# Norms of q by squares in SBUF and products with ones, and a new order of work at both ends of a gated delta-rule block

### Which function is being tuned?

```
x: [2, 512, 256]; 16 heads of q, 4 of k and v, all 128 wide
qkv = silu(causal_conv4(x @ qkv_w.T));  q, k, v = split(qkv)
q = q * rsqrt(sum(q*q) + 1e-6) * 128**-0.5;  k = k * rsqrt(sum(k*k) + 1e-6)
alpha = exp(log_sigmoid(x @ gk_w.T) / 16);  beta = sigmoid(x @ b_w.T)
for every token t, batch and head:
    S = S * alpha_t
    S = S + outer(k_t, (v_t - k_t @ S) * beta_t)
    o_t = q_t @ S
o = o * rsqrt(mean(o*o) + 1e-5) * out_norm_w * silu(x @ g_w.T)
x = layernorm(x + o @ o_w.T)
out = layernorm(x + (silu(x @ w_gate.T) * (x @ w_up.T)) @ w_down.T)
```

### What was edited?

The norms: before, TensorE transposed q into a PSUM bank (`T0`, `T1`), and ScalarE squared it there by heads, with an accumulated sum. After, ScalarE squares all of q in SBUF in one instruction at the end of the step that builds it, and TensorE multiplies each square tile by one column of ones into four columns of a bank (`N0`, `N1`), which ScalarE scales into `eps8`.

The ends: the gate product of step 0 moves into the first build; the splits of x for chunks 1 to 3 move from VectorE to ScalarE and GpSimd; three taps of the first build come after its substitution; in the last step the layer norm's scaling and the first feed-forward split come after `join_w(1)`; in the feed-forward loop the last o is scaled, turned and projected two blocks later.

```diff
-FILL = ["k", "v", "q0", "T0", "G", "T1", "K", ...]
+FILL = ["k", "v", "q0", "N0", "G", "N1", "K", ...]
@@ TensorE
-                def turn_q(b):
-                    bank = claim(f"T{b}", chain, build)
-                    silu_done.wait(pe, chain, 3)
+                def sum_q(b):
+                    bank = claim(f"N{b}", chain, build)
+                    qsq_done.wait(pe, chain, 1)
                     for h in range(GRP):
-                        last = pe.transpose(bank[:, h * P:(h + 1) * P], qT[p][:, h, b], ident)
-                    last.then_inc(q_turned.sem, 1)
+                        last = mm(bank[:, h:h + 1], lhsT=qsq[:, h, b], rhs=ones[:, 0:1], start=True, stop=True)
+                    last.then_inc(q_summed.sem, 1)
...
                     sum_decays()
+                    project_gate(0, 0)
+                    taps_done.wait(pe, 0, TILES - 1)
+                    project_gate(0, 1)
...
-                    for b in range(B):
-                        bank = claim(f"g{b}", chain, build)
...
+                    for b in range(B if chain else 0):
+                        claim(f"g{b}", chain, build)
+                        project_gate(chain, b)
...
-                if i == 5:
+                if i == 7:
                     for b in range(B):
                         o_done.wait(pe, LAST, b + 1)
                         turn_o(LAST, b, bankH[b])
-                if i == 8:
+                if i == 10:
                     project_out(LAST, 0)
                     project_out(LAST, 1)
@@ ScalarE
+            def square_q(step):
+                silu_done.wait(act, step, 3)
+                q_summed.wait(act, step - 1, 2)
+                fn(qsq[:], qT[step % 2], ACT.Square).then_inc(qsq_done.sem, 1)
+
+            def high_x(c):
+                if c == 1:
+                    act.wait_ge(ld_x, 16)
+                    act.wait_ge(xh_ready, 1)
+                fn(xb_hi[:, c], x_T[:, :, :, c * P:c * P + XW], ACT.Copy).then_inc(xh_ready, 1)
...
-                def square_q(b):
-                    q_turned.wait(act, chain, b + 1)
-                    eps_done.wait(act, last_step, 1)
-                    bank = fill[FILL.index(f"T{b}") % 3]
-                    for h in range(GRP):
-                        last = fn(bank[:, h * P:(h + 1) * P], bank[:, h * P:(h + 1) * P], ACT.Square, accum_out=qss[:, b, h:h + 1])
-                    last.then_inc(qss_done.sem, 1)
+                def keep_eps(b):
+                    q_summed.wait(act, chain, b + 1)
+                    var_done.wait(act, last_step, 1)
+                    fn(eps8[:, b * GRP:(b + 1) * GRP], fill[FILL.index(f"N{b}") % 3][:, 0:GRP], ACT.Copy,
+                       scale=4 * EPS_O * D, bias=EPS_K * 4 * EPS_O * D).then_inc(eps_done.sem, 1)
...
                 if build is not None:
+                    square_q(build)
                     exp_rows(build, 1)
@@ VectorE
-                if finish and chain - 2 >= STEPS - NC:
+                if finish and build is not None and chain - 2 >= STEPS - NC:
                     norm1_scale(chain - 2)
+                if run:
+                    join_w(1)
                 if chain == LAST:
+                    norm1_scale(chain - 2)
                     ff_low(0)
-                if run:
-                    join_w(1)
-                    if chain == LAST:
-                        ff_low(1)
+                    ff_low(1)
...
-                    taps(9)
+                    taps(9 if run else 6)
...
-                if run and build is not None and build + 1 < NC:
-                    split_x(build + 1)
...
                 if chain is None:
+                    taps(3)
                     silu(qT[0][:, 0:2], 2, 2, 2)
@@ GpSimd
+            def low_x(c):
+                pool.wait_ge(xh_ready, c + 1)
+                pool.wait_ge(xb_ready, c)
+                tt(out=xb_lo[:, c], in0=x_T[:, :, :, c * P:c * P + XW], in1=xb_hi[:, c], op=ALU.subtract).then_inc(xb_ready, 1)
```

More of the change, by code:

```diff
@@ L58 @@
 MASKED = -1e30
-FILL = ["k", "v", "q0", "T0", "G", "T1", "K", "q1", "q2", "q3", "QK0", "QK1", "KS0", "KS1", "O0", "g0", "g1", "V"]
+FILL = ["k", "v", "q0", "N0", "G", "N1", "K", "q1", "q2", "q3", "QK0", "QK1", "KS0", "KS1", "O0", "g0", "g1", "V"]
 BUILD = {"k", "v", "q0", "q1", "q2", "q3", "G", "K", "V"}
@@ L67 @@
                         ("q3", 2), ("q2", 3), ("q3", 3)]
-CHAIN = {"T0", "T1", "QK0", "QK1", "KS0", "KS1", "g0", "g1"}
+CHAIN = {"N0", "N1", "QK0", "QK1", "KS0", "KS1", "g0", "g1"}
 CH = ["k", "v", "q0", "q1", "q2", "q3"]
@@ L194, in build_program @@
         eps8 = sb("eps8", GRP * B)
-        qss = sb("qss", B, GRP)
+        qsq = sb("qsq", GRP, B, P)
         ssum = sb("ssum", 2, B, GRP)
@@ L280, in build_program @@
             sig(n, 1) for n in ("w_hi_done", "w_lo_done", "wg_hi_done", "wg_lo_done"))
-        proj_ready, k_turned, v_turned, gram_ready, q_turned, spread_ready = (
-            sig("proj_ready", 6), sig("k_turned", 1, LAST_C), sig("v_turned", 1), sig("gram_ready", 1), sig("q_turned", 2),
+        proj_ready, k_turned, v_turned, gram_ready, q_summed, spread_ready = (
+            sig("proj_ready", 6), sig("k_turned", 1, LAST_C), sig("v_turned", 1), sig("gram_ready", 1), sig("q_summed", 2),
             sig("spread_ready", 2))
@@ L293, in build_program @@
             sig("tap0_done", 6), sig("tanh_done", 3), sig("ktok_done", 1, LAST_C), sig("coef_done", 2))
-        qss_done, dexp_done, gtanh_done, hn_copied, ht_done = (
-            sig("qss_done", 2), sig("dexp_done", 2), sig("gtanh_done", 2), sig("hn_copied", 3), sig("ht_done", 2))
+        qsq_done, dexp_done, gtanh_done, hn_copied, ht_done = (
+            sig("qsq_done", 1), sig("dexp_done", 2), sig("gtanh_done", 2), sig("hn_copied", 3), sig("ht_done", 2))
         dl_done, qs_done, ot_done, osq_done = sig("dl_done", 2), sig("qs_done", 2, FIRST_C), sig("ot_done", 2), sig("osq_done", 2)
@@ L303, in build_program @@
         eps_done, w_done, tts_done, pt_done = (
-            sig("eps_done", 1), sig("w_done", 6), sig("tts_done", 2), sig("pt_done", 2))
+            sig("eps_done", 2), sig("w_done", 6), sig("tts_done", 2), sig("pt_done", 2))
         z_prod, z_done = sig("z_prod", B * BLK), sig("z_done", B * BLK)
@@ L323, in consumed @@
                 "QK": [(pt_done, chain, b + 1)],
-                "T": [(qss_done, chain, b + 1)], "K": [(ktok_done, build, 1)], "V": [(v_done, build, 1)],
+                "N": [(eps_done, chain, b + 1)], "K": [(ktok_done, build, 1)], "V": [(v_done, build, 1)],
                 "G": [(gm_done, build, 2)],
@@ L334, in kinds @@
             if chain is not None:
-                used |= CHAIN - ({"KS0", "KS1"} if not stateful(chain) else set())
+                used |= CHAIN - ({"KS0", "KS1"} if not stateful(chain) else set()) - ({"g0", "g1"} if chain == 0 else set())
                 used |= FINISH if chain > 0 else set()
@@ L345, in conv_bank, with gate_bank @@
             if step == 0 and tile in ("q2", "q3"):
-                return bankH[int(tile[1]) - 2]
+                return bankH[3 - int(tile[1])]
             return fill[FILL.index(tile) % 3]
+        def gate_bank(step, b):
+            return (bankO, bankH[1])[b] if step == 0 else fill[FILL.index(f"g{b}") % 3]
         def schedule(emit):
@@ L506, in project, with project_gate @@
                 last.then_inc(proj_ready.sem, 1)
+            def project_gate(step, b):
+                c, bank = chunk(step), gate_bank(step, b)
+                wg_hi_done.wait(pe, group(step), 1)
+                parts = [(x[:, c, k, b, HALO:], wg_hi[:, k]) for x in (xb_hi, xb_lo) for k in range(KT)]
+                for n, (x, w) in enumerate(parts):
+                    mm(bank[:], lhsT=x, rhs=w, start=n == 0, stop=False)
+                wg_lo_done.wait(pe, group(step), 1)
+                for k in range(KT):
+                    last = mm(bank[:], lhsT=xb_hi[:, c, k, b, HALO:], rhs=wg_lo[:, k], start=False, stop=k == KT - 1)
+                last.then_inc(g_ready.sem, 1)
             def turn_o(step, b, bank):
@@ L599, in join_h @@
                             o_done.wait(pe, last_step, lv + 1)
+                        elif lv == 1:
+                            gate_done.wait(pe, 0, B)
                     for b in range(B):
@@ L658, in emit @@
                 if run:
-                    turn_q(0)
+                    sum_q(0)
                     join_h(0)
@@ L669, in emit @@
                 if run:
-                    turn_q(1)
+                    sum_q(1)
                 if build is not None and keeps_state(build):
@@ L769, in emit @@
                     project_out(last_step, 0)
+                if nxt is not None and chain == 0:
+                    project("q0", nxt, build)
                 if build is not None:
                     turn_h(0, build)
-                if nxt is not None:
+                if nxt is not None and chain != 0:
                     project("q0", nxt, build)
@@ L793, in sum_decays @@
                 coef_done.wait(pe, 0, 1)
```

(79 more changed lines are left out.)

### What did one profiled run look like?

One profiled execution on the slowest core, in us unless ns is written; L12 is line 12 of the kernel. 1 busy time (PEld: TensorE's weight loads), 2 busy tenths in 40 slices (PEclk: granted clock), 3 DMA queues, 4 the chain that ended last, 5 costly groups with the idle time before them and its releaser, 6 DMA issues.

```text
span 623.6 us, 15536 instructions
## 1 busy us (share of the span) xinstructions
PE 575.4 (92%) x5073; PEld 475.1 (76%) x5073; DVE 529.0 (85%) x2040; ACT 443.7 (71%) x1526; POOL 307.1 (49%) x376
## 2 busy tenths in 40 slices
PE   6567899999999999999999999999999987999995
PEld 6556778787878787878787878787878764999995
DVE  3898999999989999989899999998999977546554
ACT  3447698988786989887869898868698895552331
POOL 2535453836474548364745483657454531243332
PEclk9878999999999999999999999999999997999998
DMA  7332020102120201021302010101010140000000
GB/s 235 129 71 73 2 66 10 30 14 67 26 66 11 69 9 32 10 69 24 68 11 73 5 36 7 25 19 40 6 36 6 22 190 1 1 2 17 2 19 34
DMA packets 15536, 25.43 MB, mean 41 GB/s; under 512 B 4704, under 2 KB 9184, under 8 KB 15072
## 3 DMA queue, kind: packets, MB, share of 16 engines
q1 hardware_dynamic: 15456, 24.44, 14.2%
HBM read 21.75 MB, written 1.11 MB: 37 GB/s over the span
## 4 chain that ended last, share of the span: by engine, by line
PE 51%; DVE 35%; ACT 5%; issue 4%; DMA 2%; POOL 1%; SPq 0%; POOLq 0%; DVEq 0%; ACTq 0%
PE bank L505 7%; DVE conv L1269 6%; DVE zprod L1307 6%; PE bank L827 6%; DVE zsub L1311 5%; PE bank L701 4%; PE bank L524 4%; PE bank L843 3%; PE bank L640 3%; DVE qT L1276 3%; PE bank L745 3%; DVE R L1392 3%; PE bank L708 2%; ACT bank L1018 2%; DVE gated L1425 2%
## 5 line engine op out<-in xcount | busy, mean ns | idle before, releaser
L1269 DVE SCALAR_TENSOR_TENSOR conv<-bank,w_conv,conv 128x256 f32<-128x256 f32 x288 | 125.2, 479 | 15.1 <-ACT conv L887 13.1
L1665 POOL TENSOR_TENSOR HF<-zsub,cst 128x256 f32<-128x256 f32 x32 | 22.4, 721 | 157.0 <-DVE zsub L1311 148.9
L1307 DVE TENSOR_TENSOR zprod<-sub,zsub 128x20 f32<-128x20 f32 (+15 forms) x512 | 76.3, 191 | 0.0
L1311 DVE TENSOR_REDUCE zsub<-zprod 128x4 f32<-128x20 f32 (+15 forms) x512 | 74.8, 189 | 0.0
L887 ACT ACTIVATE conv<-bank,w_conv 128x256 f32<-128x256 f32 x96 | 44.5, 469 | 36.5 <-PE bank L505 29.1
L505 PE MATMUL bank<-xb_hi,w_hi 128*128 128x262 f32 x192 | 64.2, 334 | 5.8 <-ACT bank L1018 4.9
L524 PE MATMUL bank<-wo,OT 128*128 128x256 f32 x256 | 61.6, 385 | 0.0
L505 PE MATMUL bank<-xb_lo,w_hi 128*128 128x262 f32 x192 | 56.2, 293 | 0.0
L505 PE MATMUL bank<-xb_hi,w_lo 128*128 128x262 f32 x192 | 55.8, 291 | 0.0
L1640 POOL TENSOR_TENSOR HT<-HF,DT 128x512 f32<-128x512 f32 x32 | 40.1, 1272 | 30.4 <-ACT HF L1009 27.0
L1600 POOL TENSOR_TENSOR sub<-coef 128x256 f32<-128x256 f32 (+1 forms) x64 | 54.0, 863 | 0.0
(11 more groups left out here) (178 smaller groups left out, 1828.9 us busy)
## 6 DMA issues: line engine op xcount, KB each, us to landing
DT<-cum_rows SPq DMA_DIRECT2D x16, 512.0 KB, 5.0
w_raw<-wqkvT SPq DMA_DIRECT2D x3, 768.0 KB, 4.7
wg_raw<-wgT SPq DMA_DIRECT2D x4, 512.0 KB, 3.9
wo<-owT SPq DMA_DIRECT2D x4, 512.0 KB, 4.1
gx<-gram SPq DMA_DIRECT2D x16, 64.0 KB, 2.1
x_res<-xtok SPq DMA_DIRECT2D x2, 512.0 KB, 6.0
ff_all<-wgateT SPq DMA_DIRECT2D x1, 1024.0 KB, 4.8
ff_all<-wupT SPq DMA_DIRECT2D x1, 1024.0 KB, 6.8
```

Source lines behind the costliest of these rows:

```text
L1269: stt(out=conv[:, m], in0=view[:, :, HALO - i:XW - i], scalar=w_conv[:, bj * TILES + m, TAPS - 1 - i:TAPS - i], in1=conv[:, m], op0=ALU.mu ...
L1307: tt(out=zprod[:, b, :, 0:t + 1], in0=sub[:, b, :, t, 0:t + 1], in1=zsub[:, b, :, 0:t + 1], op=ALU.mult).then_inc(z_prod.sem, 1)
L1311: nc.vector.tensor_reduce(zsub[:, b, :, t + 1], zprod[:, b, :, 0:t + 1], AX.X, ALU.add)\
```

### What were the times without the change?

| | |
|---|---|
| median of 3 runs | 626.44 us (625.39 to 628.03) |
| profiled execution | 625.44 us, span 623.6 us |
| TensorE matmul busy | 575.4 us, 92% |
| VectorE busy | 529.0 us, 85% |
| ScalarE busy | 443.7 us, 71% |
| GpSimd busy | 307.1 us, 49% |
| chain that ended last | PE 51%, DVE 35%, ACT 5%, issue 4%, DMA 2% |
| busy tenths of PE in 40 slices | 6567899999999999999999999999999987999995 |
| busy tenths of DVE in 40 slices | 3898999999989999989899999998999977546554 |
| ScalarE squares of q (L1018), 128 of them | 34.0 us busy |

### What did the forecast say?

TensorE was taken to bound the kernel through the steps, VectorE close behind. Gains of 4.9 + 1 + 4 + 3.5 + 1 = 14.4 us, less 2 us for nearly full VectorE, gave 12.4 us: 614.0 us, range 607.5 to 620.5.

### Faster or slower?

New time over old: 1.0163, so slower.

| | before | after |
|---|---|---|
| median | 627.15 us (625.39 to 628.03, 4 runs) | 635.88 us (634.52 to 636.95, 4 runs) |
| ratio to before | | 1.0163, interval 1.0138 to 1.0189 |
| span of the profiled execution | 623.6 us | 635.1 us |
| TensorE busy | 575.4 us | 595.7 us |
| VectorE busy | 529.0 us | 530.8 us |

What follows compares the result with a forecast made beforehand.

Steps and rivals of the forecast that it cites:

- no change for TensorE: Norms, each step: eight one-column fp32 products estimated at about 0.9 us, replacing two transposes of q at 0.88 us.
- The reverse case: Norms: one-column products cost as much as 128-column ones, 0.91 us more in each of sixteen steps, 14.6 us, about 629 us.
- The waits for ScalarE's squares, 4.9 us in all: Norms: ScalarE loses eight squares and accumulator reads, projections stop waiting for the bank it squares in; 4.9 us gained.
- the 1 us counted for VectorE's earlier first product: Each step: VectorE's taps get their first product earlier; 1 us gained in all.
- 4 us were counted: Last step: split and normalization moved behind the W copy TensorE awaits 3.2 us, two blocks of squares gone; 4 us gained.
- The first steps' 3.5 us: Start: step 0's gate (2.79 us) moves into TensorE's idle time, VectorE loses three x splits (1.13 us each); 3.5 us together.
- was to gain 1 us: Feed-forward loop: turning the last o later spares the loop about 1 us.

### Why was the prediction wrong?

The change was forecast to bring the kernel down to 614 us (607.5 to 620.5); it took 635.88 us against 627.15 before.

The main cause: the products of q's squares with one column of ones cost TensorE its clock. The profile shows the granted clock at 1.0 from 63 to 517 us before the change, and in the same steps after it four falls to 0.5, 17.1 us in all. Each step multiplies two batches of squares, and each fall came 0.1 to 1.2 us after the second batch had begun. `v_tok` is a tile that VectorE writes once in each of the sixteen builds; the twelve intervals between its fourth and its last writing take 7.4 us longer, 7.2 of it in the four intervals with a fall. With the same products made 64 columns wide the falls in these steps are gone, these intervals take 373.0 us in place of 379.8, and the kernel takes 628.8 us in place of 635.9; with 128 columns it takes 629.8 us, though TensorE is given more to do. With transposes and squares on PSUM as before, and only the new order at the ends, it takes 622.7 us. So the norms cost 13.2 us; 7.1 of them go with the products of 64 columns (in the profiled executions 6.8 us in these middle steps and 3.4 behind them, less 2.1 us lost ahead of them), and the cause of the other 6.1 us stays open.

Step by step:

- The prediction said that the new products would be "no change for TensorE". This is the step that failed, and it failed twice. Their time was mis-sized: both batches take 1.58 us a step where the transposes took 0.88, and 0.9 us had been estimated, as if one column saved half of a 128-column pass. A pass takes 0.099 us with one column, 0.105 with 64 and 0.111 with 128, so the columns hardly matter; the load of 128x128 weights ahead of each is the same in all three (median 0.192 us, overlapping its neighbours). This is the smaller error: four steps at full clock took 124.42 us after and 124.40 before. The larger one is a term that the sum left at nothing without saying so: it took the clock as given, and the falls of the clock cost about 7 us in the middle steps.
- The reverse case named in the prediction (products as dear as those of 128 columns, 629 us) had the right part of the kernel and the wrong mechanism. Its condition nearly came true, 1.58 us a step against 1.79, and at full clock the steps took no longer for it. With products that wide the kernel is faster than with narrow ones.
- The waits for ScalarE's squares, 4.9 us in all, did go, and 18.7 us of ScalarE's busy time with them. They bought nothing that shows, nor did the 1 us counted for VectorE's earlier first product: at full clock a step takes as long as before. That the longer products took the place of the waits is likely, but was not tried.
- For the last step 4 us were counted, for the wait for the W copy and two blocks of squares. With the ends alone this step takes 4.1 us less up to the feed-forward loop (31.45 against 35.51 us), but the agreement is in part luck. The wait fell from 3.2 to 0.6 us, as forecast. The rest, 1.5 us, is what the clock can account for: it was at half for 6.8 us of this step before and not at all with the ends alone, and four passes of q by k took 3.54 us then and 1.98 us here. That half-clock stretch began at 517.1 us, during the wait for the W copy; whether the wait caused it was not tried. In the whole change the step takes 1.9 us more than before (37.45 us), with 13.7 us at half clock.
- The first steps' 3.5 us didn't come: the fourth `v_tok` is 2.6 us later, 2.45 with the ends alone. The start of the substitution did move from 29.57 to 26.15 us, but a GpSimd split now lies beside it and holds VectorE for over 2 us, and three taps moved behind it; `v_tok` of the first build comes at 38.77 us against 38.63. In the next steps the clock was at half from 71.0 us for 10.2 us with the ends alone, where before it was at half from 56.3 us for 6.8 us. Whether this makes the 2.45 us is open.
- The feed-forward loop was to gain 1 us and gained 0.4 (82.35 against 82.75 us).
- Not settled: what the norms cost in the last step. Behind the last `v_tok` the kernels with more time at half clock are, by and large, the longer ones (113.7 us with none, 119.8 with 13.7), but the first fall there, at 519.8 us, comes ahead of that step's products (523.6 us), at the end of a wait of 2.2 us for ScalarE; 64 columns in that step alone gave no faster kernel (636.7 us). The early steps' falls also differ from kernel to kernel, and of each kernel one execution's stretches were read.

The Trainium skill, page "TensorE: Matmul & The Clock Gate", section "What's actually happening", says that the clock depends on how busy the array has been, and that activity releases the throttle. The trace agrees that the clock changes with what TensorE does, but shows that a busy engine isn't enough: it was busy 3.57 us of 3.57 ahead of a fall, with products of one and of 32 columns among those of 128. Here the measurement decides.

### What carries over to other kernels?

Replacing a wide instruction by a thin one on TensorE can save less than its columns suggest (here 0.111 us a pass became 0.099), and it can take the clock from what follows (here for 3.4 or 6.8 us at a time); look for half-clock stretches in the granted clock, not in the busy share. If a sum over partitions by a column of ones is wanted inside a dense kernel, try the same product with more columns of ones: here 64 in place of one took 7 us off the kernel. Judge two changes apart: here a gain of 0.5% was buried under a loss of 2%.

### What was not expected of the hardware?

- TensorE's clock fell to half (1.2 of 2.4 GHz) after products of one column and small ones, at two of the four falls with no gap in the engine's work since the step's first product with ones. In the three kernels with one-column products in the middle steps there were ten such falls in 36 intervals, each 0.1 to 1.2 us after a step's second batch had begun; in the five without there was none in 60. In the middle steps each us at half clock cost 0.42 to 0.46 us of the kernel (7.4 for 17.1, 4.7 for 10.2, 5.8 for 13.7).
- A pass with one column takes 0.099 us on the chain, one with 128 columns 0.111.
- A small VectorE instruction can be held as long as a GpSimd one lasts. After the change, VectorE's timeline in the first build (start us, us; two products, the first of them long):

```profile
25.27 0.96 DVE L1510 TENSOR_SCALAR Dd<-Dd 128x128 f32<-128x128 f32 x1
26.15 2.40 DVE L1347 TENSOR_TENSOR zprod<-sub,zsub 128x4 f32<-128x4 f32 x2
28.52 0.24 DVE L1351 TENSOR_REDUCE zsub<-zprod 128x4 f32<-128x4 f32 x2
28.71 0.25 DVE L1347 TENSOR_TENSOR zprod<-sub,zsub 128x8 f32<-128x8 f32 x2
```

and GpSimd's beside it:

```profile
23.45 2.70 POOL L1628 TENSOR_TENSOR sub<-coef 128x256 f32<-128x256 f32 x3
26.11 2.35 POOL L1719 TENSOR_TENSOR wg_lo<-wg_raw,wg_hi 128x1024 fp32r<-128x1024 f32 x1
```

The two products over 4 elements a partition took 2.40 us, those over 8 elements 0.25 us; the long pair ends as GpSimd's split of the gate weights does. Before the change the pair took 0.23 us, and the same split, 10 us earlier, lay beside another VectorE instruction, which took 1.81 us where it takes 0.28 after the change. The Trainium skill, page "GPSIMD Engine Reference", section "1. Specifications", says that GpSimd shares its SBUF interfaces with VectorE, with contention for VectorE instructions in a two-port mode or with two SBUF inputs. The products and the instruction of 1.81 us have two SBUF inputs, and their rows agree.
